# A graph layer on one core: the last column's rows by single-row copies, and a last turn split 256 and 168

## What was changed

The rows of both ends of the last column's 40 edges are no longer gathered by GpSimd. Their 80 indices are loaded into one partition (`column_idx`); in each of the 40 looped turns the sync engine reads two of them into registers and copies two rows of `x` to a DRAM tensor `column_rows`, which one DMA then loads into `ends`. The last turn is split into its first two columns (256) and the last two (128 + 40 = 168). Turn 47's product is copied from PSUM to `pre` by VectorE, not ScalarE. VectorE's order in the last turn is changed, the first part's `keep_t` ahead of the second part's `ends_h`, and two of the three groups of filler products (`stay_busy`) ahead of the batch norm are left out, five products in all.

```diff
-    FIRST = (G - 1) * P
+    KEPT = (G - 1) * P
+    FIRST = (G - 2) * P
+    WIDTH = P + LONG
@@ sync engine
+            def move_edge(t):
+                if isinstance(t.i, int):
+                    return
+                edge_at = bass.ds(t.linear(RING, RING * t.shift + t.j - RING), 1)
+                _, rows = nc.values_load_multi_w_load_instructions(
+                    column_idx[0:1, edge_at, :].rearrange("o e s -> o (e s)"), engines=[mybir.EngineType.SP], min_val=0,
+                    max_val=N - 1, skip_runtime_bounds_check_because="each is the row of a node")
+                for side, row in enumerate(rows):
+                    sp.dma_start(column_rows[edge_at, side * D:(side + 1) * D], x[bass.ds(row, 1), :]).then_inc(
+                        column_moved, 16)
             def turn(t):
                 store_kept(t.back(RING))
                 store(t.back(RING))
                 loads(t)
+                move_edge(t)
+                if t.is_number(2):
+                    sp.wait_ge(column_listed, 2 * 16)
...
-            run_turns(sp, turn, LOOPED, TURNS + RING - 2)
+            run_turns(sp, turn, LOOPED, TURNS - 1)
+            sp.wait_ge(column_moved, 16 * 2 * LONG)
+            wait_turn(sp, turned, Turn(sp, 0, TURNS - 1).back(RING))
+            sp.dma_start(ends[0:LONG, 0, G - 1].rearrange("p s d -> p (s d)"), column_rows[:]).then_inc(column_loaded, 16)
+            for k in range(TURNS - 1, TURNS + RING - 2):
+                turn(Turn(sp, 0, k))
@@ GpSimd
-                    for tile in range(G):
+                    for tile in range(G - 1 if t.is_number(TURNS - 1) else G):
                         for side in range(2):
                             gather(tile, side)
@@ ScalarE
-            first, end = slice(0, FIRST), slice(FIRST, FIRST + LONG)
+            first, end = slice(0, FIRST), slice(FIRST, FIRST + WIDTH)
...
-            keep_pre(late)
@@ TensorE
-            stay_busy(centred_ps[b], 3)
-            pe.wait_ge(gathered[last.j], last.count(16 * 2 * G) - 2 * 16)
-            for tile in range(G - 1):
+            pe.wait_ge(gathered[last.j], last.count(16 * 2 * G) - 4 * 16)
+            for tile in range(G - 2):
...
             pe.wait_ge(end_gathered, 2 * 16)
-            nc.tensor.transpose(end_turned_ps[:, 0:LONG], ends[0:LONG, last.j, G - 1].rearrange("p s d -> p (s d)"),
+            nc.tensor.transpose(end_turned_ps[:, 0:P], ends[:, last.j, G - 2].rearrange("p s d -> p (s d)"), ident[:])
+            pe.wait_ge(column_loaded, 16)
+            nc.tensor.transpose(end_turned_ps[:, P:WIDTH], ends[0:LONG, last.j, G - 1].rearrange("p s d -> p (s d)"),
                                 ident[0:LONG, 0:LONG]).then_inc(end_turned, 1)
...
-            stay_busy(var_ps, 2)
@@ VectorE
+            wait_turn(dve, multiplied, late)
+            late_pre = pre[:, late.at(G * P):late.at(G * P) + G * P]
+            V.tensor_scalar(late_pre, pre_ps[:], bias[:], None, ALU.add).then_inc(pre_copied, 1)
```

More of the change, by code:

```diff
@@ L185, in gnn_layer @@
         ends = sb("ends", [P, RING, G, 2, D])
+        column_idx = sb("column_idx", [1, LONG, 2], I32)
         edge = sb("edge", [P, RING, G, D])
@@ L227, in banks @@
             return [ctx.enter_context(nc.psum_tensor(f"{name}{b}", shape, F32)) for b in range(2)]
+        column_rows = nc.dram_tensor("column_rows", [LONG, 2 * D], F32).ap()
         y_keep = nc.dram_tensor("y_keep", [D, TURNS * G * P], F32).ap()
@@ L301, in gnn_layer @@
         end_gathered = sem("end_gathered")
+        column_listed = sem("column_listed")
+        column_moved = sem("column_moved")
+        column_loaded = sem("column_loaded")
         end_turned = sem("end_turned")
@@ L357, in gnn_layer @@
         LATE = TURNS - 2
-        CONST_LOADED = 16 * (6 + 6 + 2 + 2)
+        assert LOOPED // RING * RING - RING == LONG
+        CONST_LOADED = 16 * (6 + 6 + 2 + 1)
         IDX_LOADED = 16 * 2
@@ L400, in store_kept @@
                 wait_turn(sp, y_kept, t)
-                edges = FIRST if t.is_number(TURNS - 1) else G * P
+                edges = KEPT if t.is_number(TURNS - 1) else G * P
                 sp.dma_start(y_keep[:, bass.ds(t.at(G * P), edges)], keep_t[:, t.j % 2, 0:edges]).then_inc(
@@ L435, in small_loads @@
                 sp.wait_ge(ends_set, 1)
+                sp.dma_start(idx[0:LONG, 0, END:EDGE_COLS], long_rows(dst)[:, END:EDGE_COLS],
+                             allow_slow_non_contiguous=True).then_inc(const_loaded, 16)
                 for k, table in enumerate((dst, src)):
-                    sp.dma_start(idx[0:LONG, k, END:EDGE_COLS], long_rows(table)[:, END:EDGE_COLS],
-                                 allow_slow_non_contiguous=True).then_inc(const_loaded, 16)
-            run_turns(sp, turn, LOOPED, TURNS + RING - 2)
+                    sp.dma_start(column_idx[0:1, :, k], long_rows(table)[:, END:EDGE_COLS].rearrange("p o -> o p"),
+                                 allow_slow_non_contiguous=True).then_inc(column_listed, 16)
+            run_turns(sp, turn, LOOPED, TURNS - 1)
[4 more added lines that the diff above has]
+                turn(Turn(sp, 0, k))
             wait_turn(sp, y_ready, Turn(sp, 0, NODE_TURNS - 1), PIECES)
@@ L471, in _ @@
             nc.gpsimd.memset(next_first[:], int(BIG)).then_inc(pads_set, 1)
-            nc.gpsimd.memset(pre[:, (TURNS - 1) * G * P + FIRST + LONG:], 0.0).then_inc(pads_set, 1)
+            nc.gpsimd.memset(pre[:, (TURNS - 1) * G * P + FIRST + WIDTH:], 0.0).then_inc(pads_set, 1)
             nc.gpsimd.memset(real[:], 0.0).then_inc(mean_cleared, 1)
@@ L504, in gather @@
                 def gather(tile, side):
-                    landed = end_gathered if t.is_number(TURNS - 1) and tile == G - 1 else gathered[t.j]
+                    landed = end_gathered if t.is_number(TURNS - 1) and tile == G - 2 else gathered[t.j]
                     at = t.j * G + tile
-                    rows = LONG if landed is end_gathered else P
-                    index = idx[:, side, at:at + 1] if early else gather_idx[0:rows, t.j, side, tile:tile + 1]
+                    index = idx[:, side, at:at + 1] if early else gather_idx[:, t.j, side, tile:tile + 1]
                     pool.indirect_dma_start(
-                        out=ends[0:rows, t.j, tile, side, :], out_offset=None, in_=x,
+                        out=ends[:, t.j, tile, side, :], out_offset=None, in_=x,
                         in_offset=bass.IndirectOffsetOnAxis(ap=index, axis=0),
@@ L709, in _ @@
             nc.scalar.activation(ends_sq[:, first], centred_ps[b][:, first], ACT.Square).then_inc(squared, 1)
-            keep_pre(late)
             act.wait_ge(end_turned, 1)
-            nc.scalar.copy(ends_t[:, b, end], end_turned_ps[:, 0:LONG]).then_inc(end_copied, 1)
+            nc.scalar.copy(ends_t[:, b, end], end_turned_ps[:, 0:WIDTH]).then_inc(end_copied, 1)
             wait_turn(act, h_ready, last.back(2))
@@ L716, in _ @@
             act.wait_ge(end_centred, 1)
-            nc.scalar.activation(ends_sq[:, end], end_centred_ps[:, 0:LONG], ACT.Square).then_inc(end_squared, 1)
+            nc.scalar.activation(ends_sq[:, end], end_centred_ps[:, 0:WIDTH], ACT.Square).then_inc(end_squared, 1)
             wait_turn(act, ln_ready, last)
@@ L720, in _ @@
             act.wait_ge(end_var, 1)
-            nc.scalar.activation(ends_ln[:, end], end_var_ps[:, 0:LONG], ACT.Ln, bias=eps[:], scale=1.0).then_inc(end_ln, 1)
+            nc.scalar.activation(ends_ln[:, end], end_var_ps[:, 0:WIDTH], ACT.Ln, bias=eps[:], scale=1.0).then_inc(end_ln, 1)
             act.wait_ge(end_ln, 1)
@@ L732, in _ @@
                                  scale=1.0).then_inc(pre_copied, 1)
-            nc.scalar.activation(pre[:, last_pre + FIRST:last_pre + FIRST + LONG], end_pre_ps[:, 0:LONG], ACT.Identity,
+            nc.scalar.activation(pre[:, last_pre + FIRST:last_pre + FIRST + WIDTH], end_pre_ps[:, 0:WIDTH], ACT.Identity,
                                  bias=bias[:], scale=1.0).then_inc(end_pre, 1)
@@ L890, in _ @@
             centre(late)
-            first, end = slice(0, FIRST), slice(FIRST, FIRST + LONG)
+            first, end = slice(0, FIRST), slice(FIRST, FIRST + WIDTH)
             b = last.j % 2
             wait_turn(pe, edge_copied, last)
-            firsts = first_pre_ps[:].rearrange("c (k s p) -> c s k p", s=2, p=P)
-            nc.tensor.matmul(firsts[:, 0], wt_edge[:, 0, :], edge_t[:, last.j], start=True, stop=False)
-            nc.tensor.matmul(firsts[:, 1, 0], wt_edge[:, 1, :], edge_t[:, last.j, 0], start=False, stop=False)
+            for half in range(2):
+                nc.tensor.matmul(first_pre_ps[:, half * P:(half + 1) * P], wt_edge[:, half, :], edge_t[:, last.j, 0],
+                                 start=half == 0, stop=False)
             variance(late)
@@ L904, in stay_busy @@
                 for _ in range(times):
-                    nc.tensor.matmul(bank[:, FIRST:G * P], ident[:], ident[:], start=True, stop=True)
```

(26 more changed lines are left out.)

## The program it belongs to

```python
# x [100000, 64], edge_attr [25000, 64] f32; src, dst [25000], dst sorted
h = relu(layernorm(x))
z = concat([h[dst], h[src], edge_attr], axis=1)             # [25000, 192]
signal = softplus(batchnorm(z @ W_core.T + b_core))          # statistics over all edges
gate = sigmoid(batchnorm(z @ W_filter.T + b_filter))
out = x + h + segment_sum(gate * signal, dst)
```

## Where the time went without the edit

| | before |
|---|---|
| time, median of 3 | 765.92 us |
| the profiled execution: its own time | 766.21 us |
| the profiled execution: span | 764.5 us |
| TensorE, VectorE, ScalarE, GpSimd busy | 54%, 74%, 50%, 74% |
| DMA | 89.95 MB, mean 118 GB/s |

### One profiled run, no edit

One profiled execution on the slowest core, in us unless ns is written; L12 is line 12 of the kernel. 1 busy time (PEld: TensorE's weight loads), 2 busy tenths in 40 slices (PEclk: granted clock), 3 DMA queues, 4 the chain that ended last, 5 costly groups with the idle time before them and its releaser, 6 DMA issues. The chain is left out here.

```text
span 764.5 us, 8772 instructions
## 1 busy us (share of the span) xinstructions
PE 410.0 (54%) x1218; PEld 227.3 (30%) x1218; DVE 563.7 (74%) x1208; ACT 382.0 (50%) x885; POOL 564.5 (74%) x610
## 2 busy tenths in 40 slices
PE   1667667776656666665566666755333333333310
PEld 0233333343333333333233333443222222222200
DVE  2788888889999998998998997676445544554440
ACT  1444555444545444545555444488665566556610
POOL 7777777777777777777777777647777777777774
PEclk9985767768888888787876788975555555555555
DMA  6155555545555555555555554312111111111000
GB/s 177 39 170 170 172 170 161 162 143 155 179 168 161 168 174 160 170 171 170 170 170 164 146 163 112 97 45 68 54 48 52 53 53 47 52 53 53 28 23 13
DMA packets 48908, 89.95 MB, mean 118 GB/s; under 512 B 14803, under 2 KB 22021, under 8 KB 48895
## 3 DMA queue, kind: packets, MB, share of 16 engines
q1 hardware_dynamic: 29736, 70.59, 28.7%
q0 software_dynamic: 18960, 19.10, 11.1%
q10 hardware_dynamic: 199, 0.13, 0.1%
HBM read 51.52 MB, written 38.41 MB: 118 GB/s over the span
## 5 line engine op out<-in xcount | busy, mean ns | idle before, releaser
L509 POOL DMA_INDIRECT ends<-in_x,gather_idx x360 | 339.7, 943 | 109.7 <-issue 107.9
L566 POOL DMA_INDIRECT out<-edge,scatter_idx x156 | 151.2, 969 | 59.2 <-issue 36.0
L847 PE MATMUL var_ps<-ends_sq,mean_of 128*128 128x512 f32 x96 | 77.7, 903 | 88.8 <-ACT ends_sq L664 87.4
L672 ACT ACTIVATE node_ln<-node_var,eps 128x17 f32<-128x17 f32 x46 | 14.3, 310 | 211.2 <-DVE node_var L1082 211.2
L839 PE MATMUL centred_ps<-ends_t,centre_of 128*128 128x512 f32 x96 | 64.3, 756 | 56.2 <-ACT ends_t L629 56.1
L1116 DVE SCALAR_TENSOR_TENSOR row_ps<-node_y,row_ps 128x448 f32<-128x448 f32 x138 | 74.5, 540 | 12.2
L954 PE MATMUL turned_ps<-ident,ends_t 128*128 128x128 f32 x194 | 53.5, 430 | 45.0 <-ACT ends_t L747 39.5
L852 PE MATMUL pre_ps<-edge_t,wt_edge 128*128 128x256 f32 x192 | 75.9, 538 | 0.8 <-ACT pre L649 0.8
L1125 DVE TENSOR_TENSOR node_y<-row_ps,nodes 128x448 f32<-128x448 f32 x138 | 73.5, 532 | 3.2
L1272 DVE COPY scatter_idx<-run_idx 128x4 int32 (+1 forms) x48 | 8.2, 171 | 89.3 <-DMA out<-edge,scatter_idx 89.3
L866 PE MATMUL pre_ps<-ends_h,wt_nodes 128*128 128x512 f32 x96 | 70.9, 831 | 0.6 <-DVE ends_h L1134 0.6
(11 more groups left out here) (189 smaller groups left out, 800.6 us busy)
## 6 DMA issues: line engine op xcount, KB each, us to landing
nodes<-in_x SPq DMA_DIRECT2D x45, 544.0 KB, 5.2
out<-node_y SPq DMA_DIRECT2D x45, 544.0 KB, 3.1
y_keep<-keep_t SPq DMA_DIRECT2D x48, 128.0 KB, 2.4
nodes<-y_keep SPq DMA_DIRECT2D x48, 128.0 KB, 2.6
ends<-in_x,gather_idx POOLq DMA_INDIRECT x360, 2.3
edge<-in_edge_attr SPq DMA_DIRECT2D x48, 88.0 KB
out<-edge,scatter_idx POOLq DMA_INDIRECT x195, 2.2
edge<-in_edge_attr SPq DMA_DIRECT2D x49, 40.0 KB
```

Of the source, the lines that this page charges most:

```text
L509: pool.indirect_dma_start(out=ends[0:rows, t.j, tile, side, :], out_offset=None, in_=x, in_offset=bass.IndirectOffsetOnAxis(ap=index, axis=0),
L566: pool.indirect_dma_start(out=out, out_offset=index, in_=value[:, t.j, tile, :], in_offset=None).then_inc(scattered[t.j], 16)
L847: nc.tensor.matmul(var_ps[:], mean_of[:], ends_sq[:], start=True, stop=True).then_inc(var_done, 1)
```

## Forecast, written ahead of the run

GpSimd's gathers were taken to bound the kernel; without the last two, the last arrival comes about 2.5 us earlier, of which 1.6 us reaches the aggregation and the end: 765.92 - 1.6 = 764.3 us, between 763.0 and 766.4.

## Measured

Change in run time: -0.15%.

The kernel takes 764.87 us where it took 766.09 (medians of 16 executions each, taken together): 1.22 us less, a ratio of 0.9985 with a 95% interval of 0.9978 to 0.9992. The profiled execution took 764.93 us and its span is 763.1 us. The executions of one kernel lie mostly on two levels about 1.5 us apart (the kernel before mostly from 765.7 to 766.6 us and from 767.1 to 767.9 us), so a median is read only beside that of the kernel before from the same group of runs.

The account below looks back on a forecast made before the run.

Parts of the forecast that it names:

- The last arrival comes about 2.5 us (two gathers) earlier: End of GpSimd's gather stream: dropping the last two gathers brings the last arrival about 2.5 us earlier, not all reaching the end.
- The new second chain starts when TensorE is through with turn 47's product, at about 493.0.: Last turn's second part, 168 columns: starts after TensorE's turn 47 work, at about 493.0 us and not 492.1.
- From 40 to 168 columns costs about 0.19 us in a product: Second part's chain: widening costs about 0.19 us a product (1.5 ns a column), about as little per ScalarE and VectorE step.
- The forecast's 493.0 and 498.0 us: Last turn: second part's start at about 493.0 us, statistics aggregated at about 498.0 where it was 499.63.
- The sync engine's 80 copies cost nothing: Sync engine in the looped turns: 41.9 us waited in 110 us, so about 2 us more a turn fits; gathers do not wait.
- The strongest way to the other side: TensorE without five fillers drops to 1.2 GHz; some 3.5 us of products nearly double, about 767.8 us; slower had chance 0.17.

## Review

### Why the time came out near the forecast, and which step failed

The forecast was 764.3 us, 1.6 us less; the medians gave 764.87 us, 1.22 us less, inside the forecast range. The forecast had given its highest chance, 0.50, to a gain of more than 0.2%; the measured one is 0.15% (0.08 to 0.22%). The direction and the place were right, and the reason it gave for the gain was mostly wrong.

**The main cause** is the new split of the last turn, together with the small moves on VectorE and ScalarE beside it. In the kernel before, the last turn's first part had three columns: it could start only when the third one had landed (turned at 492.06 us), and then took 7.57 us for 384 columns up to the aggregation of the statistics at 499.63 us. Now it has two columns: it is turned at 491.27 us, 0.79 us earlier, and aggregation follows after 6.98 us, 0.59 us sooner. 0.79 + 0.59 = 1.38 us is the whole gain in the trace, and it is carried on to the end (last scatter at 753.63 instead of 755.04 us). The path goes through TensorE's order: the first part's turning and centring stand ahead of turn 47's product, and that product stands ahead of the turning of the last columns. The product starts at 492.73 us now; its row in the kernel before is

```profile
493.98 1.02 PE L866 MATMUL pre_ps<-ends_h,wt_nodes 128*128 128x512 f32 x2
```

so the 40 rows are turned at 493.79 us instead of 494.93. Most of the gain needs no copies: with the last column's gathers put back on GpSimd and the rest of the change kept, the kernel took 765.11 us beside 766.17 for the kernel before and 764.78 for the full change. That is 1.06 us for the rearrangement and 0.33 us for the copies, the latter too small for the timed runs alone to show. With only the split put back to 384 and 40, and the copies, the move of turn 47's copy and the missing fillers kept, the kernel was no faster than before (ratio 1.0006, 0.9997 to 1.0015); it took 768.16 us, beside 766.73 with only the gathers put back in the same group of runs.

**"The last arrival comes about 2.5 us (two gathers) earlier", and that arrival is what the gain starts from.** This step failed. The two gathers are gone and nothing ahead of them moved, but their arrival was hardly a limit: it was worth about 0.33 us. With the rows in place long before and only the split undone, TensorE still turned them at 494.81 us instead of 494.93, because they stand in its order behind turn 47's product. With the gathers kept and the new split, TensorE waited for them for 0.39 us. The forecast read the lateness of a row (494.93) as the lateness of its data; the row of before showed no wait for a DMA in front of it, while the first part's row showed one of 1.05 us.

**"The new second chain starts when TensorE is through with turn 47's product, at about 493.0."** The mechanism was right, the size off: the 40 rows are turned at 493.79. The forecast left out that the new first part would itself wait for its data: it starts at 491.27, after 1.00 us of waiting for a gather issued at 486.97 us. The sync engine issues four loads of 128 KB from 484.96 us, just ahead of that gather. With these loads held back until after the first part was turned, the first part was turned at 490.04 us without a wait, the 40 rows at 492.83, and the statistics were aggregated at 497.29 us. The Trainium skill says that each DMA engine takes turns between the queues it has work for, a packet at a time ("DMA: Bandwidth & Descriptors", Queues, rings and completion order); a gather slowed by loads on another queue agrees with that, though no run here shows the packets.

**"From 40 to 168 columns costs about 0.19 us in a product" and as little in the other steps.** The products of 168 columns took 0.52 to 0.55 us where the line between 0.39 and 0.91 gives 0.58, so that term was good. The chain as a whole did not even grow: 4.46 us from the turning of the 40 rows to the aggregation, against 4.70 before. It took 4.69 us with the new split and turn 47's copy put back on ScalarE, and 4.70 us with the copy on VectorE and the split put back to 384 and 40, so both are needed. The forecast's 493.0 and 498.0 us leave 5.0 us for this chain. It was 0.54 us shorter and started 0.79 us later, and aggregation came at 498.25 us. That the total came within 0.25 us is two misses that nearly cancel, which is luck.

**The sync engine's 80 copies cost nothing.** Right in the trace: 1.73 us a turn, out of waiting that fell from 253 to 159 us between 60 and 440 us, with the gathers where they were.

**The strongest way to the other side, TensorE at its lower clock without the fillers.** It did not happen: the products kept the high clock. These are the windows from 480 to 500 us, first of the kernel before, then of the kernel after; the third number from the end is the granted clock:

```profile
480.00:500.00 20.00, 16.22 (x73) 10.05 (x72) 12.25 (x28) 8.92 (x21) 10.77 (x12) 1.00 0.35 92
```
```profile
480.00:500.00 20.00, 16.02 (x74) 9.78 (x72) 14.00 (x35) 9.29 (x23) 8.88 (x10) 1.00 0.34 94
```

It is 1.00, 2.4 GHz, in both, and putting the five fillers back changed nothing (764.69 beside 764.78 us).

What stays open: the new split was not run without the copy's move and VectorE's new order, so what it brings alone is not known. And the kernel before had a median of 767.54 us in one group of runs and 766.17 us in another. One trace shows a part of such a difference: in an execution of the changed kernel that took 766.41 us the gathers took 946 ns on average and not 944, the third column's last gather started at 490.43 us and not at 489.46, and aggregation came 0.94 us later. What makes the gathers longer was not found.

### What to carry to other kernels

Ask of the row that comes last whether it waited for its data or only stands behind other work in its engine's order; data brought earlier pays for the first and not for the second. At a barrier that needs every part, cut the last batch so that its first part needs only what has arrived early: here the new cut, with the small moves around it, was worth about three times the two gathers that were taken off GpSimd (1.06 and 0.33 us). Then look at what else is on the DMA queues in that stretch, since prefetches for the next stage can delay the gather that everything waits for: here the rows were there by 490.04 us with the prefetches held back and at 491.27 without that.

### What the runs showed of the hardware that was not expected

- A gather of 128 rows of 256 B was there 2.56 us after its start (started at 489.50, its rows turned at 492.06 after a wait for it), and one of 40 rows after 2.34 us (491.74 to 494.08). The one that started at 486.97 us, just behind four loads of 128 KB, was there at 491.27, 4.3 us after. With these loads held back the same gather, started at 486.88, took at most 3.16 us.
- A register load of two indices took 649 ns on the sync engine, and the issue of a 256-byte copy with its address in a register 542 ns, no less than that of a 128 KB store of `keep_t` (470 ns).
- The same product of 512 columns took 1.10 us in one execution and 2.04 us in another at the same place of the same kernel (478.43 and 478.68 us), by the level that TensorE's clock was at (granted 1.00 and 0.50 from 478.4 to 480.8 us). That shifted turn 47 by 0.94 us and the end not at all.
